# Inverse square roots of five layer norms: seed and corrections on VectorE, or one power on GpSimd

### What does this kernel compute?

```python
def _layernorm(x, axis=-1, eps=1e-05):
    m = jnp.mean(x, axis=axis, keepdims=True)
    v = jnp.var(x, axis=axis, keepdims=True)
    return (x - m) / jnp.sqrt(v + eps)
...
    xn = (x - mu) * jax.lax.rsqrt(var + LN_EPS) * ln_gamma + ln_beta
...
    x = x + _L0_xattn_ref(_layernorm(x, axis=-1), ctx_768, ...)
    x = x + _L0_attn_ref(_layernorm(x, axis=-1), ...)
    x = x + _L0_ffn_ref(_layernorm(x, axis=-1), ...)
    return x
```

### What was edited?

Stages 3 to 8 of each norm leave VectorE. Stage 2 writes the scaled variance itself, GpSimd raises it to the power -0.5, and the pass that normalises waits for that. The lists shrink to four stages a norm; GpSimd's list gets `RB.a` ahead of `X1.a`, and `RC.0 RC.1` at its end. The power of the first norm stands in GpSimd's program ahead of the loads of the mask.

```diff
-    "B1.0 B2.0 B3.0 B4.0 B5.0 B6.0 B7.0 LP:7 B8.0 B9.0 AC:7 T1.0 OT1.1 KT0.0 KT1.0 WO.1 SC0.0 B0.1 B1.1 B2.1 B3.1 B4.1 B5.1 "
-    "SC1.0 B6.1 B7.1 B8.1 B9.1 SM1.0 SM0.0 T1.1 SG.0 SR.0 PV.0 KT0.1 KT1.1 SC0.1 SM0.1 SC1.1 SM1.1 PJ.0 SG.1 C0.0 C1.0 SR.1 "
-    "C2.0 PV.1 C3.0 C4.0 C5.0 C6.0 C7.0 C8.0 C9.0 PJ.1 C0.1 X3.0 C1.1 C2.1 C3.1 C4.1 C5.1 XR.0 C6.1 C7.1 C8.1 C9.1 KA.0 "
+    "B1.0 B2.0 B3.0 LP:7 AC:7 T1.0 OT1.1 KT0.0 KT1.0 WO.1 SC0.0 B0.1 B1.1 B2.1 B3.1 "
+    "SC1.0 SM1.0 SM0.0 T1.1 SG.0 SR.0 PV.0 KT0.1 KT1.1 SC0.1 SM0.1 SC1.1 SM1.1 PJ.0 SG.1 C0.0 C1.0 SR.1 "
+    "C2.0 PV.1 C3.0 PJ.1 C0.1 X3.0 C1.1 C2.1 C3.1 XR.0 KA.0 "
...
+            def inverse_deviation(key, n, own):
+                pool.wait_ge(ln_link[key], 3)
+                pool.tensor_tensor(lw[:, n, 1, own], lw[:, n, 0, own], minus_half[:, own], ALU.pow).then_inc(ln_power[key], 1)
...
+            pool.memset(minus_half[:], -0.5).then_inc(half_made, 1)
+            pool.wait_ge(half_made, 1)
+            inverse_deviation("x", 0, slice(0, 2))
             for r in range(P // NQ):
                 pool.dma_start(mraw[r * NQ:(r + 1) * NQ, :], mask[0, 0, :, :]).then_inc(mask_in, 16)
...
+                if stage < 3:
+                    after(dve, ln_link[key], stage)
+                else:
+                    dve.wait_ge(ln_power[key], 1)
...
                 elif stage == 2:
-                    dve.tensor_scalar(w[:, own], mv[:, n, own, 1], -0.5 * scale, -0.5 * shift, ALU.mult, ALU.add)
-                    last = dve.tensor_scalar(w2[:, own], mv[:, n, own, 1], -1.6875 * scale, -1.6875 * shift, ALU.mult, ALU.add)
-                elif stage == 3:
-                    last = dve.tensor_scalar(y[:, own].bitcast(I32), w[:, own].bitcast(I32), -0.5, RSQRT_SEED, ALU.mult, ALU.add)
-                elif stage in (4, 7):
-                    by = w if stage == 4 else w2
-                    for a in part:
-                        one = slice(a, a + 1)
-                        last = dve.scalar_tensor_tensor(out=q[:, one], in0=y[:, one], scalar=by[:, one], in1=y[:, one],
-                                                        op0=ALU.mult, op1=ALU.mult)
-                elif stage == 5:
-                    last = dve.scalar_tensor_tensor(out=q[:, own], in0=q[:, own], scalar=5.0 / 3.0, in1=q[:, own], op0=ALU.add, op1=ALU.mult)
-                elif stage in (6, 8):
-                    last = dve.scalar_tensor_tensor(out=y[:, own], in0=q[:, own], scalar=1.25 if stage == 6 else 2.25, in1=y[:, own],
-                                                    op0=ALU.add, op1=ALU.mult)
+                    last = dve.tensor_scalar(w[:, own], mv[:, n, own, 1], scale, shift, ALU.mult, ALU.add)
```

More of the change, by code:

```diff
@@ L40 @@
 F32R = mybir.dt.float32r
-I32 = mybir.dt.int32
 U8 = mybir.dt.uint8
@@ L61 @@
 MASKED = 1.0e30
-RSQRT_SEED = float(0x5F3759DF - (1 << 30) - (1 << 22))
 QK = [("main", 0), ("tail", 0), ("main", 1), ("main", 2), ("tail", 1), ("main", 3)]
@@ L95 @@
     "CT:1 N0:0 CT:2 N1:0 L0:0 XB CT:3 N0:1 L1:0 N1:1 N0:2 L0:1 CT:4 L1:1 N1:2 N0:3 L0:2 CT:5 L1:2 N1:3 CT:6 N0:4 N1:4 L0:3 "
-    "L1:3 N0:5 CT:7 L0:4 L1:4 N1:5 N0:6 L0:5 L1:5 N1:6 N0:7 L0:6 L1:6 N1:7 L0:7 L1:7 X1.0 X1.1").split()
+    "L1:3 N0:5 CT:7 L0:4 L1:4 N1:5 N0:6 L0:5 L1:5 N1:6 N0:7 L0:6 L1:6 N1:7 L0:7 L1:7 RB.0 X1.0 RB.1 X1.1 RC.0 RC.1").split()
 N_WARM = 10
-LN_STAGES = 10
+LN_STAGES = 4
 PRE_ORDER = ("XT0", "XT1", "D0", "D1", "G0", "G1")
@@ L182, in perceiver_layer @@
         table_warm = sb("table_warm", [P, 2])
-        st, mv, lw = sb("st", [P, 3, 2, 6]), sb("mv", [P, 3, 2, 2]), sb("lw", [P, 3, 4, 2])
+        st, mv, lw = sb("st", [P, 3, 2, 6]), sb("mv", [P, 3, 2, 2]), sb("lw", [P, 3, 2, 2])
+        minus_half = sb("minus_half", [P, 2])
         stage = acm[:].rearrange("p h t -> p (h t)")
@@ L216, in perceiver_layer @@
         wk_staged, left_staged, ffn_staged, ln1_in = [sem(f"wk_staged{n}") for n in range(2)], sem("left_staged"), sem("ffn_staged"), sem("ln1_in")
+        half_made = sem("half_made")
         ffn_full, ffn_copied = sem("ffn_full"), sem("ffn_copied")
@@ L236, in perceiver_layer @@
         ln_link = {key: sem(f"ln_link_{key}") for key in ("x", "B0", "B1", "C0", "C1")}
+        ln_power = {key: sem(f"ln_power_{key}") for key in ("x", "B0", "B1", "C0", "C1")}
         ln_ready = {key: sem(f"ln_ready_{key}") for key in ("x", "B0", "B1", "C0", "C1")}
@@ L425, in _ @@
                     second_residual_bias(of)
+                elif name in ("RB", "RC"):
+                    inverse_deviation(f"{name[1]}{of}", "BC".index(name[1]) + 1, slice(of, of + 1))
         @block.tensor
@@ L929, in layer_norm @@
                 own = slice(part[0], part[-1] + 1)
-                w, y, q, w2 = (lw[:, n, i] for i in range(4))
-                after(dve, ln_link[key], stage)
+                w, y = (lw[:, n, i] for i in range(2))
+                if stage < 3:
+                    after(dve, ln_link[key], stage)
+                else:
+                    dve.wait_ge(ln_power[key], 1)
                 if stage == 0:
```

### Where does the old version spend its time?

One profiled execution on the slowest core, in us unless ns is written; L12 is line 12 of the kernel. 1 busy time (PEld: TensorE's weight loads), 2 busy tenths in 40 slices (PEclk: granted clock), 3 DMA queues, 4 the chain that ended last, 5 costly groups with the idle time before them and its releaser, 6 DMA issues.

```text
span 141.1 us, 3120 instructions; the slowest of 8 cores (132.5 to 141.1 us)
## 1 busy us (share of the span) xinstructions
PE 124.0 (88%) x1122; PEld 105.0 (74%) x1122; DVE 86.6 (61%) x274; ACT 83.1 (59%) x218; POOL 50.3 (36%) x95
## 2 busy tenths in 40 slices
PE   5808999989799999999799999999999959858991
PEld 5705599869698896989599797788889639647980
DVE  5811343399977857474748474944836695876752
ACT  4002105789699999999989987943321261634330
POOL 7205000100089973999365966556000200000000
PEclk9985557999999999999999999999999986999999
DMA  4389969899830000023000000000000000000011
GB/s 125 38 205 309 228 177 191 218 303 276 173 92 0 2 5 1 7 76 79 0 0 2 2 5 0 0 0 5 0 0 0 5 0 0 5 0 0 5 40 37
DMA packets 11855, 9.20 MB, mean 65 GB/s; under 512 B 5208, under 2 KB 10432, under 8 KB 11840
## 3 DMA queue, kind: packets, MB, share of 16 engines
q1 hardware_dynamic: 11104, 8.96, 25.0%
q10 hardware_dynamic: 544, 0.00, 0.2%
q0 software_dynamic: 192, 0.04, 0.2%
HBM read 8.70 MB, written 0.26 MB: 64 GB/s over the span
## 4 chain that ended last, share of the span: by engine, by line
PE 67%; DVE 11%; ACT 7%; DMA 6%; issue 5%; POOL 2%; SPq 1%; ACTq 0%; DVEq 0%
PE score L524 10%; DMA acm<-in_L_xattn_Wkv 6%; PE probT L535 5%; DVE qk_t L974 3%; PE ac_main L549 3%; PE score L593 3%; PE probT L447 3%; PE ac_tail L631 2%; PE post L631 2%; PE ac_main L550 2%; PE ac_tail L555 2%; PE ac_tail L551 2%; PE ac_main L554 2%; PE aux L504 2%; DVE qk_l L974 2%
## 5 line engine op out<-in xcount | busy, mean ns | idle before, releaser
L372 POOL TENSOR_SCALAR pr<-pr,rsum,poison 128x257 f32<-128x257 f32 x32 | 18.3, 581 | 23.0 <-DVE rsum L1020 23.0
L382 POOL TENSOR_TENSOR prT_l<-prT,prT_h 128x512 fp32r<-128x512 f32 x16 | 20.5, 1288 | 5.4 <-ACT prT_h L817 5.3
L1014 DVE CUSTOM_DVE_ANT_0 sm<-score,mbias 128x257 f32<-128x257 f32 x32 | 13.3, 423 | 11.0 <-PE score L524 7.8
L803 ACT ACTIVATE pr<-sm,nmx 128x257 f32<-128x257 f32 x32 | 16.0, 504 | 2.2 <-DVE nmx L1014 2.1
L817 ACT ACTIVATE prT_h<-prT 128x512 fp32r<-128x512 f32 x16 | 10.1, 630 | 3.8 <-PE ac_tail L555 3.5
L524 PE MATMUL score<-cT_h,qk_h 128*128 128x258 f32 x32 | 10.6, 332 | 0.7 <-DVE nmx L1014 0.6
L535 PE MATMUL probT<-ident,pr 128*128 128x128 f32 x64 | 9.8, 276 | 0.3 <-POOL pr L372 0.2
L809 ACT ACTIVATE prT<-probT 128x512 f32<-128x512 f32 x16 | 9.4, 588 | 0.1
L524 PE MATMUL score<-cT_h,qk_t 128*128 128x258 f32 x32 | 9.1, 286 | 0.0
L524 PE MATMUL score<-cT_l,qk_h 128*128 128x258 f32 x32 | 9.1, 284 | 0.0
L524 PE MATMUL score<-cT_h,qk_l 128*128 128x258 f32 x32 | 9.1, 283 | 0.0
(11 more groups left out here) (292 smaller groups left out, 351.7 us busy)
## 6 DMA issues: line engine op xcount, KB each, us to landing
cx_in<-in_ctx SPq DMA_DIRECT2D x8, 192.0 KB, 6.0
wq<-in_L_xattn_Wq SPq DMA_DIRECT2D x2, 512.0 KB, 8.9
wo<-in_L_xattn_Wo SPq DMA_DIRECT2D x1, 1024.0 KB, 11.9
wqkv<-in_L_attn_W_qkv SPq DMA_DIRECT2D x1, 768.0 KB, 12.5
acm<-in_L_xattn_Wkv SPq DMA_DIRECT2D x2, 256.0 KB, 6.9
cx_in<-in_ctx SPq DMA_DIRECT2D x8, 64.0 KB, 6.7
wvn<-in_L_xattn_Wkv SPq DMA_DIRECT2D x1, 512.0 KB, 5.1
wvt<-in_L_xattn_Wkv SPq DMA_DIRECT2D x2, 256.0 KB, 5.9
```

The costliest lines, as they stand in the source:

```text
L372: last = pool.tensor_scalar(p, p, rsum[:, j % 2, t:t + 1], poison[:, 0:1], ALU.mult, ALU.mult)
L382: pool.tensor_tensor(prT_l[:, :, cut], prT[:, :, cut], prT_h[:, :, cut], ALU.subtract).then_inc(prob_lower, 1)
L803: act.activation(pr[j % 2][:, t, :], sm[:, t % 2, :], ACT.Exp, bias=nmx[:, j % 2, t:t + 1], scale=-1.0, accum_out=ssum[:, j % 2, t:t + 1]) ...
L1014: dve.tensor_tensor_reduce(sm[:, t % 2, :], score[t % 2][:, 0:NK], mbias[:], DH ** -0.5, BIG, ALU.add, ALU.min, nmx[:, j % 2, t:t + 1]).th ...
```

### How long did it take before?

| what | before |
|---|---|
| time, median of 3 runs | 142.92 us (142.12 to 143.69) |
| profiled execution, span of its slowest core | 141.1 us (cores 132.5 to 141.1) |
| TensorE busy | 124.0 us, 88%, 1122 matmuls |
| VectorE busy | 86.6 us, 61%, 274 instructions |
| ScalarE busy | 83.1 us, 59%, 218 instructions |
| GpSimd busy | 50.3 us, 36%, 95 instructions |
| chain that ended last | TensorE 67%, VectorE 11%, ScalarE 7%, DMA 6%, issue 5%, GpSimd 2% |

### What did the forecast say?

The prediction took TensorE to bound the kernel where the change acts, with freed VectorE time becoming idle time nobody waits for. Its terms summed as 142.9 + 0.2 - 0.1, about 143.0 us, range 142.0 to 144.4.

### Faster or slower?

New time over old: 1.0201, so slower.

The kernel with the change takes 145.80 us (median of 17 runs, 143.51 to 148.13), against 142.92 us for the kernel before (17 runs, 140.23 to 145.77). The ratio is 1.0201, with a 95% interval of 1.0123 to 1.0278: slower, by 1.2 to 2.8%. The ratio leaves disturbed runs out; the profiled execution shown here is one of those that it leaves out, so its times are read stretch by stretch and not as a whole.

The account below looks back on a forecast made before the run.

Parts of the forecast that it names:

- The place: Norm ahead of self-attention, second half: second score reduction moves behind the whole norm; its exponential, on the chain, has nothing to spare.
- The term "+0.2 us": Norm ahead of self-attention, second half: second score reduction starts 0.25 us later, delaying the exponential on the chain: +0.2 us.
- The norm ahead of the feed-forward part, second half, as 0: With the power at 0.3 us, the mix ends before TensorE takes it up at 132.14: cost 0.
- The other norms as at most -0.1: First norm ends before its transposes start, later norms' first halves during queued matmuls: shorter forms give at most -0.1 us.
- The stated strongest case for faster: Last 30 us, other cores: freed VectorE time reaches the chain, three norms give 0.6 us each, 141.2 us; over 1% faster 0.10.
- The stated opposite risk: Power takes 2 us: self-attention norm costs 1.9, feed-forward norm 1.4, time 146.2 us; slower by over 1% 0.18.

### Why was the prediction wrong?

It forecast no change (143.0 us, +0.1); the time was 145.8. It had the right place, the wrong size for it, and no term for TensorE's clock.

- **Main cause.** In the norm ahead of self-attention, second half, the list of VectorE now puts the second score reduction behind the whole norm, and so behind the round trip to GpSimd. It starts 1.55 us after the variance in place of 0.77. TensorE, which waits for the softmax of these scores, is idle 2.36 us in place of 1.59, and then works at 1.2 GHz on seven of eight cores in the profiled execution, where before three did. With that reduction alone moved ahead of the pass, and all powers kept on GpSimd, the kernel took 141.61 us against 142.09, a ratio of 0.9996 with an interval of 0.9874 to 1.0118. With the kernel before and that reduction alone moved back, it took 144.57 us against 142.09.
- **The place** was right: the prediction said that this reduction has nothing to spare, as the exponential behind it lies on the chain.
- **The term "+0.2 us"** (the later reduction passed on to the exponential) **was mis-sized, in two parts.** The power was put at 0.3 us from a copy of 0.19; it took 0.55. A copy was no measure for this power. And the pass behind it was put at 0.33 us of the queue; it took 0.73, as GpSimd went straight on to its residual bias, on which the prediction had no word. With that bias put first the pass took 0.41 us again. Together the exponential came 0.75 us later, not 0.25, and TensorE was idle 0.77 us longer.
- **The step that was missing** is the clock. The prediction counted microseconds of delay and not what TensorE is granted after a longer idle time. That is 1.6 of the 2.36 us by which the last stretch (from the second output projection to the end) rose on average over the cores of the profiled execution. The mean granted clock over all runs fell less, from 0.964 to 0.955, against 0.959 to 0.944 in the two profiles, so the share is rather about 1 us. The kernel's time is that of the slowest of eight cores, so one core at half clock can be enough.
- **The norm ahead of the feed-forward part, second half, as 0:** missed by 0.16 us. The prediction took the start of the matmul, 132.14 us, as the time by which the mix had to be ready. The weight load that reads the mix stood at 131.87, only 0.31 us behind its end. The mix now comes 0.37 us later after the last projection's result, and the load waits for it: it starts 0.63 us after the loads ahead of it in place of 0.45. The part from the last projection's result to the end takes 10.17 to 10.19 us in place of 10.00 to 10.02, on all cores.
- **The other norms as at most -0.1:** right for the first norm as far as the noise lets one see, as it alone by a power gave 142.53 against 142.09 us. The gain that did come was one that the prediction had not looked for. The normalised second half, ahead of self-attention, held TensorE up before and no longer does, which gives back 0.21 us. At full clock the parts add up: 0.77 - 0.21 + 0.16 is 0.72, and the last stretch grew by 0.73 us.
- **The stated strongest case for faster** (the freed VectorE time reaches the chain) came only as these 0.21 us. The stated opposite risk had the right kind, a slow power, but asked for 2 us; 0.55 us was enough, with the slower pass behind it and the clock.

At least 0.5 us of the 2.9 us between the medians is not placed, and more if the half clock cost less than in the profile. The profiled execution of the change also entered the last stretch later than that of before (0.7 us in the mean of its cores). But the start of this kernel scatters by several us from core to core with its loads, and no run here separates that.

### What carries over to other kernels?

When work is offloaded to an idle engine, look first at what stands behind the returning wait in the queue that is in order: put independent work between the request and its use. Here one step moved ahead in the list took the loss back (from a ratio of 1.0201 to 0.9996, with intervals that do not meet). Where TensorE is already idle for more than a microsecond, look at the granted clock behind it on every core, and price further idle time with the chance of half clock too, not with its own length alone. And where a result becomes TensorE's stationary operand, take the start of its weight load as the time it is due.

### What did the runs show of the hardware?

- A GpSimd power took 0.55 us for 128 x 1 and 0.73 us for 128 x 2 elements, against 0.12 us for a memset of 128 x 2. The hops beside it cost little: 0.07 us there and 0.03 back on the chain.
- VectorE's fp32 pass over 128 x 256 in SBUF took 0.80 us when it started just after a GpSimd operation on 128 x 256 (115.71 beside 115.64), and 0.41 alone. It ended 0.15 us after the GpSimd operation. The Trainium skill (SBUF — State Buffer, SBUF: two separate sides) says that a GpSimd operation and a VectorE operation in one of its two-port modes share a port pair, which whichever starts first holds for the whole instruction; the end just behind its neighbour agrees. Which mode the pass ran in, no row names.
- Half clock did not follow every idle time of one length. Behind 1.51 to 1.60 us of idle TensorE it struck 6 cores of 24 (three kernels), behind 1.97 us six of eight, behind 2.36 us seven and behind 2.68 us all eight, in one execution each. What made the difference between cores with the same idle time stays open.
- A core at half clock took 1.71 us for the same eight projection matmuls that took 0.89 us at full clock (cores 2 and 0 of the change, in their chains of waits).
